# Cross attention with 154 keys divided as 122 and 32, the last 32 of four heads in one bank's quadrants

**Profile.** One profiled execution on the slowest core, in us unless ns is written; L12 is line 12 of the kernel. 1 busy time (PEld: TensorE's weight loads), 2 busy tenths in 40 slices (PEclk: granted clock), 3 DMA queues, 4 the chain that ended last, 5 costly groups with the idle time before them and its releaser, 6 DMA issues.

```text
span 827.3 us, 19346 instructions; the slowest of 8 cores (813.9 to 827.3 us)
## 1 busy us (share of the span) xinstructions
PE 666.2 (81%) x7634; PEld 384.9 (47%) x7634; DVE 604.3 (73%) x1511; ACT 503.9 (61%) x824; POOL 316.3 (38%) x361
## 2 busy tenths in 40 slices
PE   0177889999999899888787667959877877889987
PEld 0153444554444365566543345523545444555654
DVE  6967969999999377788678898797974626552452
ACT  3766768887888745588823475555764354445343
POOL 4848451005703054578527552457722402000000
PEclk9999999999999989999999988888989999685869
DMA  9315855200000241000200102456005113010000
GB/s 211 99 36 162 163 146 98 60 3 2 3 2 2 64 126 32 1 2 2 66 1 9 35 1 79 96 152 160 20 3 125 49 35 78 14 35 1 1 2 14
DMA packets 23450, 45.38 MB, mean 55 GB/s; under 512 B 4140, under 2 KB 15356, under 8 KB 22420
## 3 DMA queue, kind: packets, MB, share of 16 engines
q1 hardware_dynamic: 23360, 44.15, 21.3%
HBM read 37.97 MB, written 6.17 MB: 53 GB/s over the span
## 4 chain that ended last, share of the span: by engine, by line
PE 40%; DVE 28%; ACT 10%; DVEq 7%; issue 6%; POOL 5%; POOLq 3%; DMA 1%; ACTq 0%
PE ps L1737 9%; DVE mx L2489 7%; PE ps L1811 5%; PE ps L1522 4%; PE ps L1899 2%; PE ps L1768 2%; DVEq L2502 2%; DVE arena L2593 2%; PE ps L1555 2%; POOL arena L1129 2%; PE ps L1820 2%; DVEq L2531 2%; PE ps L2140 2%; DVE q L2343 2%; ACT weights L735 1%
## 5 line engine op out<-in xcount | busy, mean ns | idle before, releaser
L2489 DVE TENSOR_REDUCE mx<-ps 128x1 f32<-128x1024 f32 x160 | 191.7, 1215 | 23.2 <-PE ps L1737 21.8
L1344 ACT ACTIVATE work<-ps 128x512 f32<-128x512 f32 x320 | 182.2, 592 | 33.9 <-PE ps L1737 24.9
L1737 PE MATMUL ps<-arena 112*32 112x512 bf16 (+1 forms) x2816 | 181.2, 369 | 13.3 <-DVE mx L2489 8.4
L1811 PE MATMUL ps<-work,values 128*32 128x256 f32 (+2 forms) x1344 | 111.2, 390 | 6.8 <-issue 5.2
L1737 PEld LDWEIGHTS ps<-arena 112*32 112x32 bf16 x2816 | 73.6, 96 | 90.8 <-DVE mx L2489 17.5
L1522 PE MATMUL ps<-ident 128*128 128x512 bf16 x365 | 97.5, 403 | 9.1 <-ACT arena L1445 3.6
L1811 PEld LDWEIGHTS ps<-work,values 128*32 128x32 f32 (+2 forms) x1344 | 43.8, 112 | 36.5 <-issue 7.6
L1148 POOL TENSOR_TENSOR arena<-arena,mx 128x1232 f32<-128x1232 f32 x20 | 44.8, 2242 | 40.6 <-DVEq L2596 39.8
L1522 PEld LDWEIGHTS ps<-ident 128*128 128x128 bf16 x365 | 35.2, 103 | 49.0 <-issue 11.0
L1440 ACT ACTIVATE work<-ps 77x512 f32<-77x512 f32 x80 | 43.4, 588 | 20.6 <-PE ps L1899 20.6
L1362 ACT ACTIVATE arena<-ps 2x512 bf16<-2x512 bf16 (+2 forms) x44 | 30.7, 697 | 40.6 <-PE ps L1768 40.6
(11 more groups left out here) (258 smaller groups left out, 1343.7 us busy)
## 6 DMA issues: line engine op xcount, KB each, us to landing
arena<-in_wrows_dram SPq DMA_DIRECT2D x5, 648.0 KB, 7.3
stk<-in_wrows_dram SPq DMA_DIRECT2D x5, 648.0 KB, 11.1
bias_row<-in_bias_dram SPq DMA_DIRECT2D x2, 1584.0 KB, 11.3
self_stacks_dram<-int_mem SPq DMA_DIRECT2D x14, 216.0 KB
arena<-self_stacks_dram SPq DMA_DIRECT2D x6, 432.0 KB
arena<-in_wctxT_dram SPq DMA_DIRECT2D x2, 1296.0 KB, 8.0
arena<-self_stacks_dram SPq DMA_DIRECT2D x14, 144.0 KB
arena<-self_stacks_dram SPq DMA_DIRECT2D x9, 216.0 KB
```

The costliest lines, as they stand in the source:

```text
L1344: act.activation(probs[0:kn, slot, half * 512:(half + 1) * 512], ps[0:kn, half + 2 * (last and kt % 2), :], ACT.Exp).then_inc(at.exp_done, 1)
L1737: ins = pe.matmul(dst[c:c + 32], weights[:, c:c + 32], moving, start=True, stop=True, skip_group_check=True)
L1811: ins = pe.matmul(ps[32 * q:32 * q + VW, 6, o0:o0 + SQ], value_columns(vals, kn, kt, units[i].block(q)[0]), probs[0:kn, slot, q * SQ:(q + ...
L2489: dve.tensor_reduce(mx[:, j, i, 0:1], src, AX.X, ALU.max).then_inc(at.pass1_free, 1)
```

**Timings so far.**

| what | value |
|---|---|
| time, median of 3 runs | 825.85 us (822.84 to 826.89) |
| the profiled execution's own time | 829.27 us |
| its span (slowest core; the others 813.9 to 820.0) | 827.3 us |
| PE busy, share of the span | 666.2 us, 81% |
| DVE | 604.3 us, 73% |
| ACT | 503.9 us, 61% |
| POOL | 316.3 us, 38% |
| cross attention of the first layer, about | 336 to 416 us of the span |
| cross attention of the second layer, about | 656 to 673 us |

**Reference program.**

```python
q = quant_linear(q8, s, sm, wq2, bq2).reshape(b, n, H, D)
k = (cond @ wk2.T + bk2).reshape(b, t, H, D)
v = (cond @ wv2.T + bv2).reshape(b, t, H, D)
logits = jnp.einsum('bqhd,bkhd->bhqk', q, k) / jnp.sqrt(D) + mask
p = jax.nn.softmax(logits, axis=-1)
a = jnp.einsum('bhqk,bkhd->bqhd', p, v)
```

**Change tried.** The keys are divided as 122 and 32. The exponentials of the first 122 keys are transposed as before, in two groups of four. Those of the last 32 keys are turned by eight matmuls with the identity, where head q of the four lands on partitions 32q to 32q+31 of one bank and the two query tiles side by side; a single copy of 128 partitions by 256 columns takes them out. The values of the last 32 keys are computed four times, once in each quadrant of partitions, so that the second product of each head reads its own quadrant. A unit has three groups and copies instead of four, and the bank of a group alternates with the unit.

```diff
-        MK = S2 // 2
+        MAIN, REST = S2 - 32, 32
...
-        at_cross = MaskedAttention("cross", sem, [(0, MK), (MK, MK)], S2, 1)
+        at_cross = MaskedAttention("cross", sem, [(0, MAIN), (MAIN, REST)], S2, 1)
...
                         act.wait_ge(at.pv_done, count(2) + 1)
-                        for b in range(4):
-                            act.wait_ge(at.et_ready, 4 * count(2) + b + 1)
-                            act.activation(probs[0:MK, 2 * j + b // 2, (b % 2) * 512:(b % 2 + 1) * 512], ps[0:MK, 4 + b % 2, :],
+                        for b in range(2):
+                            act.wait_ge(at.et_ready, 3 * count(2) + b + 1)
+                            act.activation(probs[0:MAIN, j, b * 512:(b + 1) * 512], ps[0:MAIN, 4 + (count(2) + b) % 2, :],
                                            ACT.Copy).then_inc(at.probs_ready, 1)
+                        act.wait_ge(at.et_ready, 3 * count(2) + 3)
+                        act.activation(probs[:, 2 + j, 0:SQ], ps[:, 4 + count(2) % 2, 0:SQ], ACT.Copy).then_inc(at.probs_ready, 1)
...
-                for kt, (k0, kn) in enumerate(at_cross.key_tiles):
-                    for c in range(CT):
-                        ins = pe.matmul(ps[0:kn, 6 + kt, 0:C], ctxT_sb[:, c, k0:k0 + kn], wkv[:, c, C:2 * C],
-                                        start=(c == 0), stop=(c == CT - 1))
+                for c in range(CT):
+                    pe.matmul(ps[0:MAIN, 6, 0:C], ctxT_sb[:, c, 0:MAIN], wkv[:, c, C:2 * C], start=(c == 0), stop=(c == CT - 1))
+                for c in range(CT):
+                    for r in range(NB):
+                        ins = pe.matmul(ps[REST * r:REST * (r + 1), 7, 0:C], ctxT_sb[:, c, MAIN:S2], wkv[:, c, C:2 * C],
+                                        start=(c == 0), stop=(c == CT - 1), skip_group_check=True)
...
-                    k0, kn = at.key_tiles[b // 2]
-                    if 2 <= 4 * (n - n0) + b < 6:
+                    if 2 <= 3 * (n - n0) + b < 5:
                         keep_clock(2, 7)
-                    if n * 4 + b >= 2:
-                        pe.wait_ge(at.probs_ready, n * 4 + b - 1)
-                    for i in range(4):
-                        ins = pe.transpose(ps[0:kn, 4 + b % 2, i * P:(i + 1) * P], masked[:, slot, 4 * (b % 2) + i, k0:k0 + kn], identf[:, :])
+                    if n * 3 + b >= 2:
+                        pe.wait_ge(at.probs_ready, n * 3 + b - 1)
+                    if b < 2:
+                        for i in range(4):
+                            ins = pe.transpose(ps[0:MAIN, 4 + (n + b) % 2, i * P:(i + 1) * P], masked[:, slot, 4 * b + i, 0:MAIN], identf[:, :])
+                    else:
+                        for a in range(QT):
+                            for q in range(NB):
+                                ins = pe.matmul(ps[REST * q:REST * (q + 1), 4 + n % 2, a * P:(a + 1) * P],
+                                                masked[:, slot, QT * q + a, MAIN:S2], identf[:, :],
+                                                start=True, stop=True, skip_group_check=True)
                     ins.then_inc(at.et_ready, 1)
...
                         turn_probs((s - 2) % 4, count(2), 2)
-                        turn_probs((s - 2) % 4, count(2), 3)
...
-                        for kt in range(2):
-                            for q in range(NB):
-                                ins = pe.matmul(ps[32 * q:32 * q + VW, 6, 0:SQ], value_columns(values2_flat, MK, kt, NB * unit(3).g + q),
-                                                probs[0:MK, 2 * j + kt, q * SQ:(q + 1) * SQ],
-                                                start=(kt == 0), stop=(kt == 1), skip_group_check=True)
+                        for q in range(NB):
+                            pe.matmul(ps[32 * q:32 * q + VW, 6, 0:SQ], value_columns(values2_flat, MAIN, 0, NB * unit(3).g + q),
+                                      probs[0:MAIN, j, q * SQ:(q + 1) * SQ], start=True, stop=False, skip_group_check=True)
+                        for q in range(NB):
+                            rest = slice(REST * q, REST * (q + 1))
+                            ins = pe.matmul(ps[32 * q:32 * q + VW, 6, 0:SQ], value_columns(values2_flat, P, 1, NB * unit(3).g + q)[rest],
+                                            probs[rest, 2 + j, 0:SQ], start=False, stop=True, skip_group_check=True)
...
-                for kt, (k0, kn) in enumerate(at_cross.key_tiles):
+                for kt, kn in enumerate((MAIN, P)):
...
-                        dve.wait_ge(at.et_ready, 4 * (n - 3))
+                        dve.wait_ge(at.et_ready, 3 * (n - 3))
```

**After the run.** The edit saved 0.66% of the run time.

The changed kernel takes 822.88 us, median of 20 runs (815.71 to 833.53), the kernel before 827.77 us in its 20 runs (822.2 to 874.37). The ratio is 0.9934, with a 95% interval of 0.9909 to 0.9958: 5.5 us or 0.66% faster, between 3.5 and 7.5 us. The ratio compares only the runs outside the chip's slower state, so it isn't quite that of the two medians. The prediction was 819.2 us, a ratio of 0.9920.

A forecast was written before the change was run, and what follows sets the result against it. It took the closed loop between PE and ACT as the bound, hidden in part by GpSimd and VectorE: 11 x 0.63 is 6.9 us, less 0.8 for values, plus about half for clock matmuls, 6.6 us; 819.2 us, range 813.5 to 824.5.

The forecast's parts named there:

- The turn: Cross attention's loop between PE and ACT: a turn of 4.84 us falls by about 0.63 us to 4.2 us.
- The new group of 16 small instructions: PE's products for the last 32 keys, sharing the array by columns: 0.70 us instead of 0.62.
- the copy: ACT's copy behind the last keys' group: 256 columns instead of twice 512, 0.37 us instead of 1.08.
- The danger named: The 16 small instructions don't overlap: 2.2 us instead of 0.62, a turn grows 0.87 us, 836 us; slower overall given 0.05.
- The second layer: All four units of the second layer's cross attention give back 0.63 us each.
- The values' products: On PE, 12 products where 6 were: 0.4 us more once a layer, 0.8 us in all.
- four turns gained at the start: About four units at the start of the first layer's cross attention give back 0.63 us each.
- GpSimd hides the middle: Middle of the first layer: GpSimd, also quantising weights, is busy 18.52 of 20 us; no gain counted there.
- VectorE hides the end: Later in the first layer VectorE is busy 9.65 of 10 us; no gain counted for the units there.
- The clock: One pair of clock-keeping matmuls goes; dropped clock matmuls counted as about half a microsecond gained.

**Why the prediction came out right in time, and where its steps were wrong.**

**The cause of the gain.** In cross attention each unit passes in a loop between PE and ScalarE, and the change makes the last copy of that loop short: one copy of 256 columns (0.38 us) instead of two of 512 (1.08 us). A turn of the loop fell from 4.72 to 4.05 us. This is shown from two sides. With the keys divided as 122 and 32 but the four copies kept, a turn was 4.67 us and the time didn't fall (1.0045, 1.0003 to 1.0087). With one more 512-column copy on ScalarE in the changed kernel, a turn was 4.53 us, and the 0.19 us that were left of the gain are the 0.20 us by which the copies were still shorter; the time was that of before (1.0023, 0.9989 to 1.0057), in part because the clock fell in the second layer as well. The measured gain is 5.5 us (0.9934, 0.9909 to 0.9958); the prediction said 6.6.

**The turn.** Predicted 0.63 us less, measured 0.67. (The turn itself was put at 4.84 us, to the end of the last copy; from start to start of the exponentials it was 4.74 there, since the exponential begins 0.1 us before that copy's end.) The new group of 16 small instructions was put at 0.70 us and took 0.65; the copy was put at 0.37 and took 0.38. The danger named, that the small matmuls wouldn't overlap and take 2.2 us, didn't come: four column quadrants overlapped as the row-tiled scores did.

**The second layer.** Expected were four turns of 0.63 us, 2.5 us, and a little for one dropped pair of the unused matmuls that keep PE's clock up. Its four exponentials have three turns between them, which gained 0.92, 0.95 and 0.68 us: 2.54 us on every core. 0.43 us of the first is the pair (with it put back, that turn took 6.28 us instead of 5.85). So the sum came out, from other parts than were added up; what the fourth unit gained behind its exponential isn't in it.

**The values' products.** Put at 0.4 us more a layer, for 12 products where 6 were. The diff makes 15: 3 for the first keys and 12 for the last. On PE's timeline (start, length) before, core 6, first layer:

```profile
303.48 3.13 PE L1692 MATMUL ps<-arena 96*77 96x288 f32 x12
306.45 1.46 PE L1522 MATMUL ps<-ident 128*128 128x512 bf16 x6
```

and after:

```profile
306.49 1.72 PE L1693 MATMUL ps<-arena 96*122 96x288 f32 x6
308.13 1.66 PE L1696 MATMUL ps<-arena 96*32 96x288 f32 x24
309.73 1.47 PE L1524 MATMUL ps<-ident 128*128 128x512 bf16 x6
```

From start to the next group's start 2.97 us before and 3.24 after: 0.27 us more.

**The first layer: on the best cores the sum was near, and the places were wrong.** The prediction had four turns gained at the start, a middle hidden by GpSimd, later turns hidden by VectorE, and about three turns gained at the end and in between; seven turns, 4.4 us in all. The best four cores gained 4.6 us, the mean of eight is 2.4 us. The four turns at the start, counted with 2.5 us, gave nothing, and the last six gave 4.6 us on the best cores, where only about three were counted, with 1.9 us. That these two misses nearly cancel, and the time came within 1.1 us of the forecast, is luck in part.

- *GpSimd hides the middle*: right, and it takes the start as well. On core 7 the tenth exponential starts 45.68 us after the first, 45.75 before. The chain ahead of it is GpSimd with no gap over 0.2 us from 364.90 to 380.67 us. Most of what ScalarE and PE gained early only made them wait there: turn 9 grew from 5.15 to 7.67 us. With the dropped pair put back, so that the clock stays up in turn 2, the tenth exponential starts 44.6 us after the first, and with the weight work left out 38.9 us on the two cores that kept their clock. So of the early gain the clock took 1.1 us and the weight work the rest.
- *VectorE hides the end*: this is the step that failed. The prediction read VectorE as the limit because it was busy 9.65 of 10 us. It set next to nothing even before: those turns took 4.73 us but for one of 5.26, and with the weight work left out 4.71. After the change six turns gave 4.59 us on core 7, and the same 99 instructions of VectorE from the tenth exponential to the last were busy 17.18 us where they had been busy 23.12. Much of the earlier busy time was waiting inside an instruction. Before, one clipping of 96x576 elements took 0.48 us; a later one began with GpSimd's subtraction and took 2.55:

```profile
390.40 0.48 DVE L2616 TENSOR_SCALAR int_mem<-stk 96x576 bf16<-96x576 f32 x1
...
397.33 2.24 POOL L1148 TENSOR_TENSOR arena<-arena,mx 128x1232 f32<-128x1232 f32 x1 [2.93 <-DVEq L2596]
397.35 2.55 DVE L2616 TENSOR_SCALAR int_mem<-stk 96x576 bf16<-96x576 f32 x1
```

  The longest of the six such operations took 2.55 us before and 0.67 after on that core; that the shorter turns shifted the two engines against each other is read from the traces and wasn't tried. It went so on four cores, those with a span of 70.0 us (0.67 to 0.69). On the other four the longest still took 2.55 us, and their late turns were longer (on core 0, turn 13 took 5.84 us at a full clock). So on half of the cores VectorE does take part of the gain, by being held, and not by the amount of its work. The Trainium skill, page "SBUF — State Buffer", section "Who interferes with whom", says that the two engines share one pair of ports as an exclusive lock, which an instruction that uses it keeps to its end. By that rule the one that starts second, if it needs the pair, is held for the whole of the first, and the trace agrees, with 2.55 us against 0.48.
- *The clock*: the prediction counted half a microsecond gained for a dropped pair of clock-keeping matmuls and looked no further. Without the pair the granted clock fell to its lower level of 1.2 GHz on seven of eight cores behind PE's wait for the second exponential, and turn 2 took about 6.4 us instead of 4.85. With the pair put back it took 4.85 on all eight. The wait was 1.62 us with and without the pair, and 1.80 us in the kernel before, where the clock stayed: what counted was the matmuls ahead of it. Shorter turns also leave PE idle longer where it waits for VectorE's division, up to 2.1 us where it was at most 0.75 before, on core 7. Core 1 in the changed kernel:

```profile
374.32 0.41 PE L1941 MATMUL ps<-identf,oT 128*128 128x128 f32 x2 [2.06 <-DVE attn L2617]
```

  Its clock fell behind this wait. Four cores lost their clock in the later turns, and they are the four on which VectorE was held; they came 3 to 5.6 us above the 70.0 us of the others. With the pair put back and unused matmuls in those waits, seven cores kept the full clock throughout and came to 69.4 us; one clipping of 2.55 us was left on them. So the clock and the held VectorE make up the 3 to 5.6 us together, and their shares stay open. The Trainium skill, page "TensorE: Matmul & The Clock Gate", section "What's actually happening", has the clock set by how busy PE has been recently. The rows agree in so far as unused matmuls ahead of the waits kept it up; that one core of eight kept its clock in turn 2 with the same waits is left unexplained by them.

**Where the expected gain went.** With the weight work beside it left out of both kernels, the first layer's span was 72.8 us before the change and 62.6 to 64.2 after: 8.6 to 10.2 us. Of that 4.6 reach the span on four cores and 2.4 the mean. The rest goes to GpSimd's queue and VectorE's scale work in turns 5 and 9, to the clock, and in the later turns of four cores to the held VectorE.

**What stays open.** The stretch between the two layers' cross attentions, where the change only adds the 0.27 us of the second layer's values, was 244.4 us on the mean before and 245.8 after, with 242 to 249 on single cores in all kernels. Whether the rest of that belongs to the change wasn't tried. Nor do the times show the further gain that the spans have with the clock kept.

**What to carry to other kernels.**

In a loop between PE and an engine that empties PSUM, the copy behind the last matmul group counts in full; its columns cost, its partitions don't, so pack small results onto 128 partitions and copy once. A busy share near one isn't a limit when another engine can hold the instruction: compare the shortest and longest length of the same operation first, and compare windows only where they hold the same instructions. Before a loop is shortened, look for what runs beside it at its own pace, and treat matmuls that keep the clock up as part of the loop: dropping a pair of 0.43 us cost a turn 1.5 us here.

**What the runs showed of the hardware that wasn't expected.**

A copy of 32 partitions by 512 columns took the 0.6 us of one of 122, and two of 32 took 1.07 us as two of 77 took 1.08. Sixteen instructions of 32 columns by 128, spread over four column quadrants, took 0.65 us, and eight transposes of 128 by 122 took 1.09 us, as with 77 columns (1.10 us). The clock fell behind a wait of 1.62 us on seven of eight cores, and on none behind one of 1.80 us that had two more unused matmuls of 512 columns and other transposes ahead of it; while it was low, four transposes of 122 columns took 1.06 us instead of 0.60. An operation of VectorE on 96x6 elements, which took 0.22 us elsewhere, took 2.09 us while GpSimd subtracted:

```profile
370.75 2.24 POOL L1148 TENSOR_TENSOR arena<-arena,mx 128x1232 f32<-128x1232 f32 x1
...
370.92 2.09 DVE L2207 TENSOR_TENSOR wstat<-wstat 96x6 f32<-96x6 f32 x1 [0.18 <-issue]
```
